# Node stages of a two-layer graph kernel: one transpose and one product of K = 128, two norm pieces, seven output pieces

## The edit

The two halves of W1 lie in one transposed tile of 128 partitions. `mixed` and a copy of `h` lie side by side in `both`, so that a block is turned by one 128x128 transpose and a round multiplied by one product of K = 128; ScalarE makes the copy. x is loaded in an early piece of 16 blocks and the rest, without waiting for the preset of the last block, and its bias is added in the same two pieces. The second layer norm is finished in pieces of 40 and 9 blocks, the first ahead of the last round. At the end, y is scaled by turns, three on VectorE and four on ScalarE, and each of the seven turns is stored by itself, from the queues of SyncE and ScalarE in alternation.

```diff
-        m.w1t_out = sb("w1t_out", [D, D], F32)
-        m.w1t_h = sb("w1t_h", [D, D], F32)
+        m.w1t = sb("w1t", [2 * D, D], F32)
...
-    FRONT = 24
+    BEGIN = 8
+    X_FRONT = 16
+    FRONT = 40
...
         def _(sp):
+            full = (BLOCKS - 1) * P
+            sp.dma_start(m.x[:, 0:X_FRONT, :], m.t["x"][0:X_FRONT * P, :].rearrange("(b p) f -> p b f", p=P)
+                         ).then_inc(s_x_front, 16)
+            sp.dma_start(m.x[:, X_FRONT:BLOCKS - 1, :], m.t["x"][X_FRONT * P:full, :].rearrange("(b p) f -> p b f", p=P)
+                         ).then_inc(s_x, 16)
             sp.wait_ge(s_preset, 1)
-            load_blocks(sp, m.x, m.t["x"], s_x)
+            sp.dma_start(m.x[0:LAST, BLOCKS - 1, :], m.t["x"][full:N, :]).then_inc(s_x, 16)
...
                 for i in range(n):
-                    pe.transpose(bank[r % 2][0:D, i * P:(i + 1) * P], mixed[:, b + i, :], m.ident[:, :])
-                    last = pe.transpose(bank[6 + r % 2][0:D, i * P:(i + 1) * P], m.h[:, b + i, :], m.ident[:, :])
+                    last = pe.transpose(bank[r % 2][:, i * P:(i + 1) * P], both[:, b + i, :, :].rearrange("p w f -> p (w f)"),
+                                        m.ident[:, :])
...
-                hid = bank[2 + r % 2][0:D, 0:n * P]
-                pe.matmul(hid, m.w1t_out[:, :], mixed_t[r % 2][:, 0:n * P], start=True, stop=False)
-                pe.matmul(hid, m.w1t_h[:, :], normed_t[r % 2][:, 0:n * P], start=False, stop=True).then_inc(s_hid_ps, 1)
+                pe.matmul(bank[2 + r % 2][0:D, 0:n * P], m.w1t[:, :], both_t[r % 2][:, 0:n * P], start=True, stop=True
+                          ).then_inc(s_hid_ps, 1)
...
-                nc.scalar.copy(mixed_t[r % 2][:, 0:n * P], bank[r % 2][0:D, 0:n * P]).then_inc(s_in, 1)
-                nc.scalar.copy(normed_t[r % 2][:, 0:n * P], bank[6 + r % 2][0:D, 0:n * P]).then_inc(s_in, 1)
+                nc.scalar.copy(both_t[r % 2][:, 0:n * P], bank[r % 2][:, 0:n * P]).then_inc(s_in, 1)
...
+            for lo, hi in ((0, BEGIN), (BEGIN, BLOCKS)):
+                nc.scalar.copy(both[:, lo:hi, 1, :], m.h[:, lo:hi, :]).then_inc(s_beside, 1)
...
+            dve.wait_ge(s_x_front, 16)
+            add_bias(0, X_FRONT)
+            for r in range(2):
+                spread_of(r)
+            dve.wait_ge(s_x, 32)
+            add_bias(X_FRONT, BLOCKS)
+            for r in range(2, FRONT // 4):
+                spread_of(r)
+            variance(0, FRONT)
+            for r in range(FRONT // 4, len(rounds) - 1):
+                spread_of(r)
+            normal(0, FRONT, 1)
+            spread_of(len(rounds) - 1)
+            variance(FRONT, BLOCKS)
+            normal(FRONT, BLOCKS, 2)
```

`spread_of(r)` is the former body of VectorE's round (add to x, mean, difference, square, sum), `variance` and `normal` are the former steps of the norm on a piece of the columns. In the message nodes stage:

```diff
+    def store_turn(eng, r, signal):
+        b, n = turns[r]
+        if b + n < BLOCKS:
+            eng.dma_start(m.out[b * P:(b + n) * P, :].rearrange("(b p) f -> p b f", p=P), m.x[:, b:b + n, :]
+                          ).then_inc(signal, 16)
+        else:
+            eng.dma_start(m.out[b * P:N, :], m.x[0:LAST, b, :]).then_inc(signal, 16)
...
+            act.wait_ge(s_scale, 1)
+            for r in range(BY_DVE, len(turns)):
+                b, n = turns[r]
+                cols = slice(b * P, (b + n) * P)
+                nc.scalar.activation(y[:, cols], y[:, cols], ACT.Identity, bias=stats[:, 3:4], scale=stats[:, 2:3]
+                                     ).then_inc(s_norm_act, 1)
+            for r in range(1, len(turns), 2):
+                act.wait_ge(s_add, r + 1)
+                store_turn(act, r, s_out_act)
...
-            dve.tensor_scalar(y[:, :], y[:, :], stats[:, 2:3], stats[:, 3:4], ALU.mult, ALU.add).then_inc(s_norm, 1)
+            dve.engine_nop().then_inc(s_scale, 1)
+            for b, n in turns[:BY_DVE]:
+                cols = y[:, b * P:(b + n) * P]
+                dve.tensor_scalar(cols, cols, stats[:, 2:3], stats[:, 3:4], ALU.mult, ALU.add).then_inc(s_norm_dve, 1)
...
-            sp.wait_ge(s_add, len(turns))
-            store_blocks(sp, m.out, m.x, s_out)
+            for r in range(0, len(turns), 2):
+                sp.wait_ge(s_add, r + 1)
+                store_turn(sp, r, s_out_sp)
```

More of the change, by code:

```diff
@@ L362, in _ @@
             pe.wait_ge(s_ident, 2)
-            pieces = (w_l0[:, 0, :], w_l0[:, 1, :], w1_l0[:, 0:D], w1_l0[:, D:2 * D], w2_l0[:, :])
-            for i, w in enumerate(pieces):
-                last = pe.transpose(bank[4][0:D, i * D:(i + 1) * D], w, m.ident[0:D, 0:D])
+            for i, w in enumerate((w_l0[:, 0, :], w_l0[:, 1, :], w2_l0[:, :])):
+                pe.transpose(bank[4][0:D, i * D:(i + 1) * D], w, m.ident[0:D, 0:D])
+            last = pe.transpose(bank[4][:, 3 * D:4 * D], w1_l0[:, :], m.ident[0:D, 0:D])
             last.then_inc(s_wt_ps, 1)
@@ L407, in _ @@
             dve.tensor_copy(w_lr_t[:, :], bank[4][0:D, 0:2 * D])
-            dve.tensor_copy(m.w1t_out[:, :], bank[4][0:D, 2 * D:3 * D])
-            dve.tensor_copy(m.w1t_h[:, :], bank[4][0:D, 3 * D:4 * D])
-            dve.tensor_copy(m.w2t[:, :], bank[4][0:D, 4 * D:5 * D]).then_inc(s_wt, 1)
+            dve.tensor_copy(m.w1t[:, :], bank[4][:, 3 * D:4 * D])
+            dve.tensor_copy(m.w2t[:, :], bank[4][0:D, 2 * D:3 * D]).then_inc(s_wt, 1)
             dve.wait_ge(s_edges, 64)
@@ L1186, in attention_nodes @@
     share = sb("share", [P, BLOCKS * HEADS], F32, ctx)
-    mixed = sb("mixed", [P, BLOCKS, D], F32, ctx)
-    mixed_t = [sb(f"mixed_t{i}", [D, 512], F32, ctx) for i in range(2)]
-    normed_t = [sb(f"normed_t{i}", [D, 512], F32, ctx) for i in range(2)]
+    both = sb("both", [P, BLOCKS, 2, D], F32, ctx)
+    square = sb("square", [P, 4, D], F32, ctx)
+    both_t = [sb(f"both_t{i}", [2 * D, 512], F32, ctx) for i in range(2)]
     hidden_t = [sb(f"hidden_t{i}", [D, 512], F32, ctx) for i in range(2)]
-    s_x = sem("s_x_again")
+    s_x_front, s_x = sem("s_x_again_front"), sem("s_x_again")
+    s_beside = sem("s_h_beside")
     s_preset = sem("s_x_preset")
@@ L1220, in _ @@
             sp.wait_ge(s_h2, 2)
-            full = (BLOCKS - 1) * P
             sp.dma_start(m.h2_table[FRONT * P:full, :].rearrange("(b p) f -> p b f", p=P), m.h[:, FRONT:BLOCKS - 1, :]
@@ L1231, in turned @@
                 if r >= 2:
-                    pe.wait_ge(s_in, 2 * r - 2)
+                    pe.wait_ge(s_in, r - 1)
                 for i in range(n):
-                    pe.transpose(bank[r % 2][0:D, i * P:(i + 1) * P], mixed[:, b + i, :], m.ident[:, :])
-                    last = pe.transpose(bank[6 + r % 2][0:D, i * P:(i + 1) * P], m.h[:, b + i, :], m.ident[:, :])
+                    last = pe.transpose(bank[r % 2][:, i * P:(i + 1) * P], both[:, b + i, :, :].rearrange("p w f -> p (w f)"),
+                                        m.ident[:, :])
                 last.then_inc(s_in_ps, 1)
@@ L1239, in hidden @@
                 n = rounds[r][1]
-                pe.wait_ge(s_in, 2 * r + 2)
+                pe.wait_ge(s_in, r + 1)
                 if r >= 2:
                     pe.wait_ge(s_hid, r - 1)
-                hid = bank[2 + r % 2][0:D, 0:n * P]
-                pe.matmul(hid, m.w1t_out[:, :], mixed_t[r % 2][:, 0:n * P], start=True, stop=False)
-                pe.matmul(hid, m.w1t_h[:, :], normed_t[r % 2][:, 0:n * P], start=False, stop=True).then_inc(s_hid_ps, 1)
+                pe.matmul(bank[2 + r % 2][0:D, 0:n * P], m.w1t[:, :], both_t[r % 2][:, 0:n * P], start=True, stop=True
+                          ).then_inc(s_hid_ps, 1)
             def output(r):
@@ L1259, in _ @@
                     pe.wait_ge(s_mixed, 1 if r < 2 else 2)
+                    pe.wait_ge(s_beside, 1 if r < 2 else 2)
                     turned(r)
@@ L1288, in _ @@
                     gelu(r - 1)
-            act.wait_ge(s_var, 1)
-            nc.scalar.activation(m.rstd[:, :], m.var[:, :], ACT.Sqrt).then_inc(s_std, 1)
+            for i, (lo, hi) in enumerate(((0, FRONT), (FRONT, BLOCKS))):
+                act.wait_ge(s_var, i + 1)
+                nc.scalar.activation(m.rstd[:, lo:hi], m.var[:, lo:hi], ACT.Sqrt).then_inc(s_std, 1)
         @block.vector
@@ L1299, in _, with add_bias, spread_of @@
             chain.link(dve.reciprocal(share[:, :], share[:, :]))
-            for lo, hi in ((0, 8), (8, BLOCKS)):
-                dve.tensor_tensor(mixed[:, lo:hi, :].rearrange("p b (h f) -> p b h f", f=DH), by_head[:, lo:hi, :, 0:DH],
+            for lo, hi in ((0, BEGIN), (BEGIN, BLOCKS)):
+                dve.tensor_tensor(both[:, lo:hi, 0, :].rearrange("p b (h f) -> p b h f", f=DH), by_head[:, lo:hi, :, 0:DH],
                                   share[:, lo * HEADS:hi * HEADS].rearrange("p (b h) -> p b h", h=HEADS).unsqueeze(3
                                   ).to_broadcast([P, hi - lo, HEADS, DH]), ALU.mult).then_inc(s_mixed, 1)
[L1304 to L1307, removed]
+            def add_bias(lo, hi):
+                chain.link(dve.tensor_tensor(m.x[:, lo:hi, :], m.x[:, lo:hi, :],
```

(41 more changed lines are left out.)

## The program it belongs to

```python
h = relu(layernorm(x))
out = attention(h, edges)                       # N x 64
x = x + gelu(concat(out, h) @ W1.T + b1) @ W2.T + b2
h = relu(layernorm(x))
agg = segment_sum(h[src] + edge_attr, dst)      # N x 64
y = relu(agg @ V1 + c1) @ V2 + c2
x = x + (y - mean(y, 0)) * rsqrt(var(y, 0) + eps) * gamma + beta
```

## The kernel as it stood

| | before |
|---|---|
| time, median of 3 runs | 7274.71 us (7274.49 to 7275.52) |
| profiled execution: time, span | 7273.11 us, 7271.3 us |
| attention nodes: first instruction on VectorE | 5169.05 us |
| first piece of h2 issued to DRAM (L1219) | 5229.08 us |
| first gather of the message stage on GpSimd | 5239.77 us |
| message nodes: first matmul | 7205.79 us |
| granted TensorE clock, 5175 to 5215 us | 1.00 |
| granted TensorE clock, 5160 to 5169 us and 5225 to 5240 us | 0.50 |

### One profiled run, no edit

How to read it: one execution, slowest core, us unless ns; L and a number is a source line. 1 busy time by engine, 2 the same in 40 slices (tenths; PEclk the granted TensorE clock), 3 DMA queues, 4 the chain that set the end, 5 groups by cost and what they waited for, 6 DMA issues and landing times. The chain is left out here.

```text
span 7271.3 us, 76898 instructions
## 1 busy us (share of the span) xinstructions
PE 4213.4 (58%) x19023; PEld 4021.1 (55%) x19023; DVE 4450.5 (61%) x7849; ACT 713.7 (10%) x1072; POOL 4588.8 (63%) x4809
## 2 busy tenths in 40 slices
PE   2011115777767777777677777777534444566666
PEld 1011115776766776677677766667433444555665
DVE  9999975666767776776777776768512222222232
ACT  6201100000000000000000000000100000000001
POOL 0000037777777777777777777776177777777774
PEclk9975555555555555555555555555655555555555
DMA  2000014444434444444344444443111111111111
GB/s 37 0 0 0 0 46 125 119 119 116 120 109 125 125 122 119 118 116 117 110 127 124 120 120 118 117 114 113 46 53 53 53 53 53 53 54 54 53 53 30
DMA packets 634439, 600.62 MB, mean 83 GB/s; under 512 B 383267, under 2 KB 389795, under 8 KB 633719
## 3 DMA queue, kind: packets, MB, share of 16 engines
q10 hardware_dynamic: 180384, 320.64, 13.5%
q0 software_dynamic: 153344, 157.33, 10.1%
q1 hardware_dynamic: 300246, 117.47, 6.4%
HBM read 480.76 MB, written 114.19 MB: 82 GB/s over the span
## 5 line engine op out<-in xcount | busy, mean ns | idle before, releaser
L857 POOL DMA_INDIRECT rows<-gr_table,row_of x3192 | 3038.0, 952 | 976.1 <-issue 970.3
L1373 POOL DMA_INDIRECT edge_rows<-h_table,src_sb x1568 | 1481.7, 945 | 531.9 <-issue 474.3
L888 PE MATMUL bank<-terms,hot_sum 128*128 128x68 f32 x6448 | 1466.3, 422 | 586.8 <-DVE acc L1023 583.8
L888 PEld LDWEIGHTS bank<-terms,hot_sum 128*128 128x128 f32 x6448 | 1412.2, 331 | 624.3 <-DVE hot_sum L1044 622.3
L878 PE MATMUL bank<-gl_step,hot_t 128*128 128x64 f32 x6448 | 1458.9, 421 | 228.3 <-DVE hot_t L1012 139.3
L878 PEld LDWEIGHTS bank<-gl_step,hot_t 128*128 128x128 f32 x6448 | 1421.8, 333 | 241.7 <-DVE hot_t L1012 228.0
L1394 PE MATMUL bank<-message,edge_hot 128*128 128x64 f32 x3136 | 714.7, 423 | 879.1 <-DVE message L1456 879.1
L1394 PEld LDWEIGHTS bank<-message,edge_hot 128*128 128x128 f32 x3136 | 683.5, 330 | 910.2 <-issue 910.2
L1456 DVE TENSOR_TENSOR message<-bank,edge_rows 128x512 f32<-128x512 f32 x196 | 135.5, 691 | 1071.4 <-DMA edge_rows<-h_table,src_sb 1068.6
L1064 DVE TENSOR_TENSOR z<-bank,rows 128x512 f32<-128x512 f32 x403 | 277.0, 687 | 732.3 <-DMA rows<-gr_table,row_of 729.6
L698 POOL DMA_INDIRECT rows<-gr_table,row_of x32 | 50.1, 1567 | 957.3 <-DVE row_of L729 947.9
(11 more groups left out here) (267 smaller groups left out, 3348.4 us busy)
## 6 DMA issues: line engine op xcount, KB each, us to landing
place_b<-place_rows ACTq DMA_DIRECT2D x403, 256.0 KB
gr_rows<-rows ACTq DMA_DIRECT2D x403, 256.0 KB, 3.5
rows_again<-gr_rows ACTq DMA_DIRECT2D x403, 256.0 KB
rows<-gr_table,row_of POOLq DMA_INDIRECT x3224
gl_step<-gl_table SPq DMA_DIRECT2D x1612, 32.0 KB
edge<-in_edge_attr SPq DMA_DIRECT2D x97, 512.0 KB, 3.4
edge_rows<-h_table,src_sb POOLq DMA_INDIRECT x1568, 2.4
pen_s<-pen_rows ACTq DMA_DIRECT2D x104, 32.0 KB
```

The lines of the kernel that those rows point to most:

```text
L857: pool.indirect_dma_start(rows[k][:, g, :], None, m.gr_table[:, :], bass.IndirectOffsetOnAxis(m.row_of[:, tile:tile + 1], 0)).then_inc(s_g ...
L888: last = pe.matmul(sums_of(r % SUM_SLOTS, g // GROUP_TILES), hot2[r % LAG][:, g, :], by_tile[:, g, :], start=g % GROUP_TILES == 0, stop=g ...
L1373: pool.indirect_dma_start(rows[h % U][:, e, :], None, m.h2_table[:, :], bass.IndirectOffsetOnAxis(m.src[:, tile:tile + 1], 0)).then_inc(s_ ...
```

## Expected

TensorE was taken to pace the node stage's rounds at 3.88 us, and gathers the message stage. Node stage 12 plus end 7.5 gave 19.5 us saved, so about 7255 us, range 7249 to 7263.

## Measured

New time over old: 0.9964, so close to no change.

| | before | after |
|---|---|---|
| median (20 runs each) | 7274.76 us | 7258.09 us |
| fastest, slowest | 7272.24, 7316.13 us | 7254.05, 7268.56 us |
| executions above 7300 us | 5 of 20 | 0 of 20 |
| ratio after/before, 95% interval | | 0.9964 [0.9952, 0.9977] |
| span of the profiled execution | 7271.3 us | 7253.8 us |

The medians differ by 16.7 us; the ratio of 0.9964 would be 26 us, its interval 17 to 35 us. The kernel before has two groups of executions, 7272 to 7277 and 7313 to 7316 us, and all of them are in the comparison; the kernel after has none near the upper group. By plain means the kernels are 24.0 us apart (7284.1 and 7260.1 us), and 14.0 us when the five executions of the upper group are left out (7274.1 us). So there are two things to explain.

A forecast was written before the change was run, and what follows sets the result against it.

The forecast's parts named there:

- Rounds near VectorE's pace: Node stage: one product for two and four transposes for eight cut a round from 3.88 to about 2.6 us.
- The end: Kernel's end: first store issued about 2.6 us after scaling starts instead of 10.23, about 7.5 us saved.
- the rest only shifts: Message stage between node stage and end: paced by its gathers, it should merely shift, its length unchanged.
- The node stage's 12 us: Node stage: first store at about 5214 instead of 5229 us, 15 us saved without interference, taken as 12.
- the hold: Node stage's early rounds: a VectorE tensor_scalar held under GpSimd's work until 5181 or 5185 us costs 3 to 6 us.
- Starting the rounds early: Node stage's start: with 16 blocks of x loaded first, the first add comes at about 5177 instead of 5183 us.
- The kernel before as one time, and the clock: Node stage: lighter TensorE work leaves its clock at 0.5, rounds about 5.1 us, 13 us lost, about 7280; slower 0.03.

## Review

### Why the prediction was right or wrong

The median after, 7258.09 us, is 3 us above the forecast of 7255 and inside its range of 7249 to 7263. The ratio of all executions, 0.9964, makes 7248.5 us of the 7274.7 before, just below that range; its interval reaches from 7240 to 7258. Two steps failed. The forecast counted from one time of the kernel before, 7274.7 us, as if all its executions took it, and looked for the low clock in the changed kernel only; a third of the executions of the kernel before were 40 us longer. And the node stage's saving was put at 12 us and was 7.1. That the median came so near is in part luck: the two stretches saved 14.5 us where 19.5 were forecast, and the median's other 2 us lie in the spread between executions.

**Main cause.** Below 7300 us the kernels are 14.0 us apart by their means, and the traces show 14.5 us in two places: 7.1 in the node stage and 7.4 at the end. In the node stage the merged product takes a round of four blocks from 3.88 to 2.62 us; with the merge alone the stage's first store came 10.0 us sooner. At the kernel's end the store starts behind the first scaled turn, and the end takes 12.66 us instead of 20.05. Beside that the kernels with the merged product have lost the group of executions 40 us longer, 21 of 64 in the kernel before and 0 of 41 with the merge; five such executions of 20 make 10.0 us of the 24.0 by which the means of all executions differ.

**Rounds near VectorE's pace (right).** Forecast about 2.6 us, measured 2.62 us where TensorE sets it and 2.49 us with the merge alone, where VectorE does. Of the 1.26 us the product gives 0.86 (forecast 0.91) and the four transposes fewer 0.40 (forecast 0.4).

**The end (right).** Forecast 7.5 us saved, measured 7.4; the store begins 2.87 us behind the start of the scaling (forecast 2.6). It holds with the new end put alone into the kernel before: 12.6 us from the scaling to the end of the span. That the rest only shifts held as well: from the first store of normed rows to the next stage's first issue it took 9.86 us (before 9.92).

**The node stage's 12 us (wrong size).** The prediction had 15 us, less 3 for an instruction held by GpSimd, the low end of its own 3 to 6; measured were 7.1 us. Two terms make the difference. The first add was put at 5177, 8.0 us into the stage, and came at 10.0: TensorE turns the third group of blocks and forms the second hidden product ahead of the first output, at a granted clock of about 0.5. And the hold was put at 3 us and took 5.9: the `tensor_scalar` outlived two of GpSimd's instructions (4.81 us instead of 0.17), and the subtraction behind it waited for the third (1.66 us instead of 0.42). 15 - 2.0 - 5.9 is 7.1. What follows the first add beside the hold was put at 37 us, though its terms (30, 2.4 and 3.8) give 36.2, and took 37.1. With that scaling written as a tensor_tensor the first store came 6.1 us sooner and the median fell to 7250.86 us; with GpSimd's work moved behind the norm it came 6.6 us sooner. The Trainium skill, "SBUF — State Buffer", "Who interferes with whom", says that a `tensor_scalar` in a two-port mode contends with GpSimd, and a VectorE instruction with two SBUF inputs only with a GpSimd instruction that reads SBUF. The traces agree: under the iota the tensor_tensor took 0.16 us and under the memset 0.17, and the subtraction was held only under the cast.

**Starting the rounds early (wrong, and more than given back).** The prediction took the first add at 5177 us, which the early load of x was to allow, as part of the 15 us. With the merge but without the early load and the split norm, the first store came at 50.0 us of the stage, with them at 52.95. They start the adds 4.0 us earlier, at the time when GpSimd works: the hold grows from 1.05 to 5.9 us, 2.4 us of the bias add move in between the rounds, and VectorE waits 0.7 us more for TensorE, against about 1 us that the split norm saves. Without the merge they changed the time by nothing that can be measured (ratio 1.0002, interval 0.9976 to 1.0028).

**The kernel before as one time, and the clock (wrong, and the wrong way round).** The prediction feared that lighter TensorE work would leave the changed kernel at a granted clock of 0.50, a loss of 13 us. What happened is that the kernel before does this: in 21 of 64 executions it is 40 us longer. No execution of it was profiled there, but one of the kernel with the old node stage and the new end was: 0.50 from 5170 to 5270 us, a round of 7.34 us, 39.9 us in all. The mean granted clock over the program says the same of the kernel before itself: 0.535 to 0.537 in 16 of its long executions, 0.538 to 0.540 in 28 of the others, and the 0.003 between them is what a node stage at 0.50 would cost by estimate. Of 41 executions with the merged product none is there. The forecast counted from one time of the kernel before, and left this out; it is most of the difference between 16.7 us by medians and 26 us by the ratio. The Trainium skill, "TensorE: Matmul & The Clock Gate", "What's actually happening", says that the throttled state is the default and activity releases it. The trace differs in part: 80 us in which the profile counts TensorE as busy without a gap did not release it. What TensorE does at the stage's start may matter: with three 128x512 products of K = 128 ahead of the old rounds, none of ten executions was in the long group, which by chance alone would happen in about 2 of 100 cases. Why the old rounds sometimes do not raise the clock, and whether K = 128 itself, the shorter round or the different start of the stage prevents this in the merged kernels, stays open.

**Open.** After's own executions spread over 14.5 us, seven of 20 above 7262 us, while the kernel with the scaling as a tensor_tensor, which has no such hold, keeps to 6.4 us in ten runs. Some of it is spread of other stages: over eight traces the node stage began anywhere within 4.1 us, and the time from the next stage's first issue to the scaling of y varied by 4.4 us. In the profiled execution of after TensorE sat idle 2.2 us twice, first behind the held VectorE and then behind the bias add that followed, and after that ran at the low clock for some 7 us:

```profile
5185.41 1.07 PE L1257 MATMUL bank<-w2t,hidden_t 64*128 64x64 f32 x8 [2.20 <-DVE x_sb L1322]
...
5190.28 1.07 PE L1257 MATMUL bank<-w2t,hidden_t 64*128 64x64 f32 x8 [2.21 <-DVE x_sb L1322]
...
5191.90 1.97 PE L1248 MATMUL bank<-both_t,w1t 128*64 128x512 f32 x2
5193.80 1.97 PE L1257 MATMUL bank<-w2t,hidden_t 64*128 64x64 f32 x8
```

A longer stay at that clock would make such a spread. The mean granted clock is 0.5377 in the seven and 0.5382 in the other 13, which points that way by less than the last digit of a single reading; no execution of the upper part was profiled, so this is argued, not shown.

### What to carry to other kernels

Before VectorE's work is moved earlier, look at what GpSimd does then: a 0.17 us `tensor_scalar` that came under the iota took 4.81 us here, to the end of the memset behind the iota, and the same scaling as a `tensor_tensor` took 0.16 us. Two products of K = 64 are worth merging to one of K = 128 where TensorE sets the pace; after it the next engine does (here at 2.49 us, of 3.88), so size the gain by that one. When the times of the kernel before fall in two groups, find out what the groups are before forecasting: a change can win more by ending one of them than by its own sum.

### What the runs showed of the hardware

- VectorE, waiting since 5177.39, did not get its turn when GpSimd's iota ended at 5179.5; the memset that followed at 5179.47 went first, and the `tensor_scalar` ended only at 5182.20. With the early load and the split norm alone the same happened: asked at 5182.31 under the iota, ended at 5185.47 with the memset that had followed at 5182.74. Between memset and cast the `tensor_scalar` got through, 0.07 us behind the cast's start.
- The hold goes both ways: the cast took 3.39 us instead of 1.48 when VectorE's bias add of 128x2112 was already running, and a tensor_tensor of 128x4 that met this cast took 0.42 us instead of 0.17.
- TensorE's granted clock can stay at 0.50 (1.2 GHz) for a whole stage of 100 us, though for 80 of them the profile counts TensorE as busy without a gap. In the profiled execution of the kernel before, with the same rounds, the first transposes took 0.42 us each at 5171.58 and 0.27 us at 5174.49, and the clock was 1.00 (2.4 GHz) from there to 5221.
